# Causal attention's weights and first queries and keys between the last tiles of the ternary feed-forward stage

### What is the reference?

```python
# third stage: tokens are independent of each other
gate, up = bitlinear(x, w_gate), bitlinear(x, w_up)        # act_quant(x) @ ternary weights
x = layernorm(x + bitlinear(fwht(silu(gate) * up), w_down))  # act_quant: per token, by its largest value
# fourth stage: 16 heads of 32, 512 tokens
kqv = x @ Wqkv + bqkv
scores = einsum('bsnh,btnh->bnst', k, q) / sqrt(32)          # one triangle, the rest is -10000
out = einsum('bnkq,bknh->bqnh', softmax(scores, axis=2), v) @ Wo + bo
x = layernorm(x + out)
```

### What does the change do?

A new class `CausalStart` holds what the causal stage needs first: the weights' tiles, the first sequence's transposed input, queries, keys, mask, bias, and their semaphores, laid out in memory that the ternary stage does not use or no longer uses. The ternary stage calls it. Its pipeline ends with step 15; what was left of tiles 13, 14 and 15 is written out in an order of its own, with the calls between. Tile 15 uses the buffers of `z2` for its `y` and `yT`. Six of the eight low parts of weights that VectorE made in group 0 go to GpSimd, and the other two stay with VectorE. In front of the first group two of the four low parts go to GpSimd too. The normalisation of tiles 13 to 15 moves into the causal stage's group 0, and tile 15's statistics too.

```diff
+class CausalStart:
+    PIECES = [(0, 0), (1, 0), (0, 1), (1, 1)] + [(2, c) for c in range(NF)] + [(0, 2), (1, 2), (0, 3), (1, 3)]
+    BY_GPSIMD = [piece for piece in PIECES if piece[0]]
...
+    def w_highs(self, act, n):
+        w, c = self.PIECES[n]
+        act.wait_ge(self.w_loaded[n], 16)
+        act.activation(self.piece(self.wH, w, c), self.piece(self.raw, w, c), ACT.Copy,
+                       scale=self.SCALE if w == 0 else 1.0).then_inc(self.w_high, 1)
...
+    def kv_lows(self, pool, n):
+        w, c = self.PIECES[n]
+        pool.wait_ge(self.w_high, n + 1)
+        pool.tensor_tensor(self.piece(self.wL, w, c), self.piece(self.raw, w, c),
+                           self.piece(self.wH, w, c).bitcast(F32), ALU.subtract).then_inc(self.kv_low, 1)
...
# ternary_ffn, the DMA queue
+            sp.wait_ge(weights.kept, 12)
+            sp.wait_ge(up_ready, CH * TILES)
+            for n in range(4):
+                then.load_weights(sp, n)
+            sp.wait_ge(z_ready, CH * TILES)
+            then.load_bias(sp)
+            for n in range(4, 12):
+                then.load_weights(sp, n)
...
# GpSimd
+            pool.wait_ge(butterfly, 3 * TILES)
+            then.kv_lows(pool, 1)
+            then.masked_above(pool)
+            then.kv_lows(pool, 3)
+            for j in range(2):
+                then.stack(pool, 0, j, 1)
+            for t in (LAST - 2, LAST - 1):
+                norm.root(pool, 0, t)
...
# ScalarE
-            for t in range(-1, TILES + 4):
+                if t == LAST:
+                    for f in range(NF):
+                        then.x_highs(act, f)
+                shift_y(t - 2)
+
+            for t in range(-1, TILES):
                 step(t)
+            for n in range(3):
+                then.w_highs(act, n)
+            keep_yT(LAST - 2)
+            then.warm(act)
+            keep_zT(LAST - 1)
+            keep_y(LAST - 1)
+            keep_zT(LAST)
+            then.w_highs(act, 3)
+            shift_y(LAST - 1)
+            keep_y(LAST)
+            then.high(act, 0, 0, banks[0])
+            keep_yT(LAST - 1)
+            shift_y(LAST)
+            then.high(act, 0, 1, banks[1])
+            keep_yT(LAST)
...
# VectorE
+                if t == LAST:
+                    then.x_lows(dve, 0)
+                    then.x_lows(dve, 1)
+                    round_y(t - 2)
+                    add_down(t - 3)
+                    then.x_lows(dve, 2)
+                    then.x_lows(dve, 3)
+                    then.q_lows(dve, 0)
+                    return
...
+            for n in range(3):
+                butterfly_stage(LAST, n)
+            then.scale_bias(dve)
+            peaks(LAST - 1)
+            norm.statistics(dve, 0, LAST - 3)
+            add_down(LAST - 2)
+            round_y(LAST - 1)
+            peaks(LAST)
+            then.low(dve, 0, 0, banks[0])
+            then.q_lows(dve, 2)
+            round_y(LAST)
+            dve.wait_ge(then.masks, 4)
+            then.low(dve, 0, 1, banks[1])
+            norm.scale(dve, 0, LAST - 3)
+            add_down(LAST - 1)
+            norm.statistics(dve, 0, LAST - 2)
+            norm.statistics(dve, 0, LAST - 1)
+            add_down(LAST)
...
# TensorE
+                if t == LAST:
+                    pe.wait_ge(silu_ready, CH * TILES)
+                    for f in range(NF):
+                        if f >= 2:
+                            pe.wait_ge(z_ready, CH * TILES - 3 + f)
+                        then.turn_x(pe, f)
+                down(t - 3)
...
+            turn_y(LAST - 2)
+            turn_z(LAST - 1)
+            down(LAST - 2)
+            products(LAST - 1)
+            turn_z(LAST)
+            then.project(pe, 0)
+            products(LAST)
+            turn_y(LAST - 1)
+            then.project(pe, 1)
+            down(LAST - 1)
+            turn_y(LAST)
+            down(LAST)
...
# causal_attention
         def _(sp):
+            stack(sp, 0, 0, 0)
+            stack(sp, 0, 1, 0)
             past.over(sp)
-            sp.dma_start(bias[:], qk_bias).then_inc(bias_loaded, 16)
-            for n, (w, c) in enumerate(pieces):
...
         def _(pool):
             past.over(pool)
+            past.norm.root(pool, 0, B * NT - 1)
...
+            for n in (4, 5, 6, 7):
+                first.kv_lows(pool, n)
+            stack(pool, 1, 0, 1)
+            first.kv_lows(pool, 9)
+            stack(pool, 1, 1, 1)
+            first.kv_lows(pool, 11)
...
# VectorE, group 0 of the causal stage
-                if n < 8:
-                    w_lows(n + 4)
+                if n in (4, 6):
+                    first.q_lows(dve, n + 4)
+                if n == 0:
+                    past.norm.statistics(dve, 0, B * NT - 1)
+                if n in (1, 2, 3):
+                    past.norm.scale(dve, 0, B * NT - 4 + n)
...
# TensorE
-            past.over(pe)
...
             score(0)
+            past.over(pe)
```

More of the change, by code:

```diff
@@ L985, in keep_q, with __init__, left, right @@
         act.activation(self.qT[:, t % 2].rearrange("p f n -> p (f n)"), source[:, 0:D], ACT.Copy).then_inc(self.qT_ready, 1)
-def ternary_ffn(nc, block, names, past, start, w_ternary, weights, X, norm_tiles, banks, ident):
+class CausalStart:
+    DH, GH = 32, 4
+    SCALE = DH ** -0.5
+    MASKED = -10000.0
+    PARTS = ((0, 1, 0), (0, 0, 1))
+    PIECES = [(0, 0), (1, 0), (0, 1), (1, 1)] + [(2, c) for c in range(NF)] + [(0, 2), (1, 2), (0, 3), (1, 3)]
+    BY_GPSIMD = [piece for piece in PIECES if piece[0]]
+    def __init__(self, nc, names, begin, top, gpsimd_copies, wqkv, qk_bias, X, banks, ident):
+        m = self.m = Memory(nc, None, names, "causal_start")
+        self.nc, self.begin, self.end, self.top, self.bottom = nc, begin, begin, top, top
+        self.wqkv, self.qk_bias, self.X, self.banks, self.ident = wqkv, qk_bias, X, banks, ident
+        GH = self.GH
+        self.wH, self.wL = self.right("wH", [P, NF, 3 * D]), self.right("wL", [P, NF, 3 * D])
+        self.raw = nc.alloc_sbuf_tensor_at("causal_raw", [P, NF, 3 * D], F32, offset=self.bottom)
+        self.xT = self.right("xT", [P, 2, NF, S])
+        self.qk = self.left("qk", [P, 2, 2, S], F32R)
+        self.bias, self.extra = self.left("bias", [P, 2 * NF]), self.left("extra", [P, NT * GH])
+        self.mask, self.lowest = self.left("mask", [P, P], I32), self.left("lowest", [P, 1])
+        self.neg, self.total = self.left("neg", [P, 2, NT * GH]), self.left("total", [P, 2, NT * GH])
+        self.weight = self.left("weight", [P, (NT - 1) * NT * GH])
+        self.count, self.inverse = self.left("count", [P, NT * GH]), self.left("inverse", [P, NT * GH])
+        self.v_column, self.weightT = self.left("v_column", [P, NF]), self.left("weightT", [P, (NT - 1) * P])
+        self.step_in = self.left("step_in", [P, NT - 1, (NT - 1) * GH])
+        self.end = begin + TernaryStart.SIZE
+        self.qS, self.kS = self.left("qS", [P, 2, GH, S], F32R), self.left("kS", [P, 2, GH, S], F32R)
+        self.w_loaded = [m.sem(f"w_loaded_{n}") for n in range(len(self.PIECES))]
+        self.bias_loaded, self.warmed, self.masks, self.scaled_bias = (
+            m.sem(n) for n in ("bias_loaded", "warmed", "masks", "scaled_bias"))
+        self.w_high, self.q_low, self.kv_low, self.x_turned, self.x_high, self.x_low, self.qk_ready, self.qk_high, self.qk_low = (
+            m.sem(n) for n in ("w_high", "q_low", "kv_low", "x_turned", "x_high", "x_low", "qk_ready", "qk_high", "qk_low"))
+        self.stacked = [[m.sem(f"{x}_stacked_by_sync"), by_gpsimd] for x, by_gpsimd in zip("qk", gpsimd_copies)]
+    def left(self, name, shape, dt=F32):
+        size = -(-int(np.prod(shape[1:])) * 4 // 32) * 32
+        self.end += size
+        return self.nc.alloc_sbuf_tensor_at(f"causal_{name}", shape, dt, offset=self.end - size)
+    def right(self, name, shape):
+        self.bottom -= int(np.prod(shape[1:])) * 4
+        return self.nc.alloc_sbuf_tensor_at(f"causal_{name}", shape, F32R, offset=self.bottom)
+    def room(self, m):
+        m.sbuf("start", [P, self.end - self.begin], U8)
+        m.sbuf("start_weights", [P, self.top - self.bottom], U8, side="right")
+    @staticmethod
+    def piece(tile, w, c):
+        return tile[:, :, w * D + c * P:w * D + (c + 1) * P]
+    def load_weights(self, sp, n):
+        w, c = self.PIECES[n]
+        sp.dma_start(self.piece(self.raw, w, c), self.piece(rows(self.wqkv), w, c)).then_inc(self.w_loaded[n], 16)
+    def load_bias(self, sp):
+        sp.dma_start(self.bias[:], self.qk_bias).then_inc(self.bias_loaded, 16)
+    def w_highs(self, act, n):
[3 more added lines that the diff above has]
+                       scale=self.SCALE if w == 0 else 1.0).then_inc(self.w_high, 1)
+    def q_lows(self, dve, n):
+        w, c = self.PIECES[n]
+        dve.wait_ge(self.w_high, n + 1)
+        dve.scalar_tensor_tensor(out=self.piece(self.wL, w, c), in0=self.piece(self.raw, w, c), scalar=self.SCALE,
```

(222 more changed lines are left out.)

151 lines of the change are left out of this document (37 added, 114 removed).

### What does the profiler show before the change?

How to read it: one execution, slowest core, us unless ns; L and a number is a source line. 1 busy time by engine, 2 the same in 40 slices (tenths; PEclk the granted TensorE clock), 3 DMA queues, 4 the chain that set the end, 5 groups by cost and what they waited for, 6 DMA issues and landing times. The chain is left out here.

```text
span 1795.8 us, 26361 instructions
## 1 busy us (share of the span) xinstructions
PE 1602.3 (89%) x8780; PEld 1128.4 (63%) x8812; DVE 1299.9 (72%) x2362; ACT 937.0 (52%) x1932; POOL 682.0 (38%) x638
## 2 busy tenths in 40 slices
PE   7999998999866999986699989999888989999995
PEld 5788875555424665655466666566557767677774
DVE  6466756666778999995567486684849999866674
ACT  3221236776665656654356366474644555554552
POOL 5034256677422333230232132231322225565563
PEclk9999999999987999998999999999999999999998
DMA  6200028433020000000512112121313100000000
GB/s 211 71 16 9 1 87 219 152 108 95 12 84 1 1 1 1 1 1 24 148 53 70 46 49 69 37 79 46 102 44 117 51 30 1 1 24 0 24 24 24
DMA packets 66849, 95.71 MB, mean 53 GB/s; under 512 B 12177, under 2 KB 28689, under 8 KB 66717
## 3 DMA queue, kind: packets, MB, share of 16 engines
q1 hardware_dynamic: 58460, 80.40, 14.6%
q0 software_dynamic: 6144, 12.60, 2.6%
q10 hardware_dynamic: 2112, 1.05, 0.2%
HBM read 56.25 MB, written 4.19 MB: 34 GB/s over the span
## 5 line engine op out<-in xcount | busy, mean ns | idle before, releaser
L2753 PE MATMUL bank<-fp_xT,fp_weights_values 128*128 128x512 f32 x704 | 187.3, 404 | 11.4 <-DVE fp_gate L2656 9.7
L1568 ACT ACTIVATE causal_probs<-bank,causal_neg 128x512 f32<-128x512 f32 (+3 forms) x256 | 134.1, 530 | 114.8 <-DVE causal_neg L1660 74.6
L2753 PEld LDWEIGHTS bank<-fp_xT,fp_weights_values 128*128 128x128 f32 x704 | 129.9, 190 | 56.8 <-DVE fp_gate L2656 18.0
L2780 PE MATMUL bank<-fp_wd,fp_hT 128*128 128x512 f32 x528 | 133.8, 394 | 4.6 <-DVE X L2678 3.4
L1458 POOL DMA_DIRECT2D causal_qS<-causal_qk x96 | 48.0, 507 | 227.6 <-DVE causal_qk L1618 227.4
L2665 DVE SCALAR_TENSOR_TENSOR fp_up<-bank,fp_weights_scales,fp_up 128x512 f32<-128x512 f32 x132 | 99.1, 751 | 44.7 <-ACT fp_up L2563 35.7
L820 DVE TENSOR_REDUCE heads_neg<-bank 128x1 f32<-128x512 f32 x128 | 86.7, 680 | 58.1 <-PE bank L869 58.0
L782 ACT ACTIVATE heads_probs<-bank,heads_neg 128x512 f32<-128x512 f32 x128 | 88.1, 689 | 77.5 <-DVE heads_neg L820 77.5
L2780 PEld LDWEIGHTS bank<-fp_wd,fp_hT 128*128 128x128 f32 x528 | 98.5, 188 | 29.0 <-issue 6.6
L1032 POOL TENSOR_TENSOR ternary_z<-ternary_z 128x1024 f32<-128x1024 f32 x16 | 37.6, 2353 | 205.8 <-DVE ternary_z L1160 205.8
L1810 PE MATMUL bank<-causal_kS,causal_qS 96*128 96x512 f32 (+3 forms) x256 | 84.4, 382 | 27.4 <-ACT causal_probs L1568 18.1
(11 more groups left out here) (256 smaller groups left out, 4127.6 us busy)
## 6 DMA issues: line engine op xcount, KB each, us to landing
pairs_xd<-X SPq DMA_DIRECT2D x64, 128.0 KB, 2.6
pairs_cd<-in_ctx SPq DMA_DIRECT2D x64, 128.0 KB, 2.7
causal_qS<-causal_qk SPq DMA_DIRECT2D x96, 64.0 KB, 2.8
causal_qS<-causal_qk POOLq DMA_DIRECT2D x96, 64.0 KB, 2.5
causal_kS<-causal_qk SPq DMA_DIRECT2D x96, 64.0 KB, 2.8
causal_kS<-causal_qk POOLq DMA_DIRECT2D x96, 64.0 KB, 2.5
X<-in_x SPq DMA_DIRECT2D x4, 1024.0 KB, 7.5
heads_cT<-in_ctxT SPq DMA_DIRECT2D x4, 1024.0 KB, 6.2
```

The lines of the kernel that those rows point to most:

```text
L1568: act.activation(probs_of(i)[:, h + one], view[:, one], ACT.Exp, bias=neg[:, G % 2, at:at + 1], accum_out=total[:, G % 2, at:at + 1]).then ...
L2753: last = pe.matmul(banks[4 + g][:], values[:, g, n % NI, of], xT[:, part, g], start=part == 0, stop=part == 1)
L2780: last = pe.matmul(banks[t][:], hT[:, n % SLOTS, a, t * P:(t + 1) * P], wd[:, c, i], start=i == 0 and k == 0, stop=i == NI - 1 and k == 2)
```

### How fast was the old version?

| | |
|---|---|
| time, median of 3 runs | 1797.99 us (1797.62 to 1799.31) |
| the profiled execution's own time | 1797.66 us |
| its span | 1795.8 us |
| TensorE busy (PE) | 1602.3 us, 89% |
| VectorE busy (DVE) | 1299.9 us, 72% |
| ScalarE busy (ACT) | 937.0 us, 52% |
| GpSimd busy (POOL) | 682.0 us, 38% |

### What happened to the run time?

The kernel now needs 1.8% less time.

The changed kernel takes 1764.94 us (median of 4 runs, 1760.69 to 1766.61), the kernel before 1797.8 us (4 runs, 1795.42 to 1799.31): a ratio of 0.982, 95% interval 0.9805 to 0.9835. The profiled execution took 1760.69 us, the fastest of the four, with a span of 1758.8 us; before, the span was 1795.8.

The account below looks back on a forecast made before the run. The prediction took the kernel to be bound by latency where the change acts, with no engine full. Gains of 24 us before the first scores and 7 us in groups 0 and 1, together 31, gave 1767 us, range 1757 to 1778.

Parts of the forecast that it names:

- The forecast of the first scores: Ternary tail to the causal stage's first scores: sequence moved into idle time, scores start about 843 instead of 867.26, 24 us.
- The step that was mis-sized: Ternary tail: added work and the overlap of tiles 14 and 15 roughly cancel, so the tail still ends near 842.
- The added work: Tail: about 2 us transposes and 7 to 10 projections on TensorE, about 8 on ScalarE, 5.5 on VectorE.
- The copies: Before the first scores: keys' low part done about 835, copies 6.0 us as before, ending about 841.
- The second gain: Causal groups 0 and 1: six of eight low parts leave VectorE for GpSimd, about 1 us a step, 7 us.
- The way to a slower kernel: Tail: ScalarE waits for all twelve weight pieces, delaying tiles over 30 us; GpSimd holds copies; about 1803 us; slower 0.03.
- The sum: Whole kernel: 24 us up to the first scores and 7 us in groups 0 and 1, together 31 us.

### Why was the prediction right?

- **The main cause** is that the causal stage's first work, a chain of transposes, splits, two projections and copies that ran by itself for 24.9 us between the ternary stage's last down product and the first scores, now runs in the idle time of the ternary stage's last tiles. After the change 1.9 us are left there, and the first scores come 41.7 us behind the last gate and up products instead of 69.9. With the projections and their copies alone put back behind the last down product the kernel took 1778.29 us, and the first scores came after 52.8 us; in a kernel that had only the new order of the tiles, with the transposes and splits out as well, they came after 63.5.

  Not all of the 24.9 us was work. ScalarE stood until the bias had landed and then loaded a table; it took the first transposed input only at 846.24, 3.9 us behind the last down product's end. ScalarE in the kernel before:

```profile
844.84 1.28 ACT L1516 ACT_TABLE_LOAD   x1 [6.98 <-DMA causal_bias<-in_causal_bias]
...
846.24 2.04 ACT L1520 ACTIVATE causal_xT<-bank 128x512 fp32r<-128x512 f32 x4
```

  In the changed kernel this load stands at 805.37, between the tiles.
- **The forecast of the first scores** was 24 us of gain, and 28.1 were measured. The step that was mis-sized concerns the tail, the stretch from the last gate and up products to the end of the last down product. The forecast was that the added work "and the overlap roughly cancel, so that the tail still ends near 842", 45 us behind the last gate and up. The tail ended after 39.9 us. With the new order of tiles and none of the causal stage's work it took 39.1, 5.9 us less than before; 1.7 of these stand in the last down product itself, 3.61 us instead of 5.30, where the granted clock no longer fell to its lower level. The added work, forecast at 2 us of transposes and 7 to 10 of projections on TensorE alone, cost only 0.7 on balance. I had set the added busy time against the gain, although the engines that took it on were waiting. The balance holds a gain of the clock too: TensorE's work in the fuller tail ran at a granted clock of 1.00, against 0.91 with the order alone and 0.85 before.
- **The order of the tiles** is not what makes the kernel faster. Alone it brought 4.4 us (1797.42 to 1792.99). With the causal work in the tail but the tiles in the old order the kernel took 1766.27 us, not separable from 1764.94; the first scores came 3.2 us later.
- **The copies** were taken at the 6.0 us of before and took 6.8 (830.74 to 837.53). The queries' copies now come right before the keys', and the keys' wait for the queue. The changed kernel's SP queue, as its timeline shows:

```profile
827.52 3.76 SPq L1126 DMA_DIRECT2D causal_qS<-causal_qk  x6
831.38 3.73 SPq L1126 DMA_DIRECT2D causal_kS<-causal_qk  x6
```

  The keys' low part was ready at 830.74, and the queue was issuing until 831.28. These copies now end last, at 837.53; the last down product, behind which the program puts the first scores on TensorE, ended at 835.67. So of the 5.1 us that the tail became shorter, 1.9 went into waiting for the copies. By these ends I estimate that faster copies alone could bring up to 1.9 us more, and a shorter tail alone nothing; no run tried either.
- **The second gain**, in groups 0 and 1 of the causal stage's 16, was put at 7 us for taking six of eight low parts (a weight less its rounded high part) from VectorE, and 6.4 were measured. The mechanism was VectorE standing in order behind ScalarE's high part of each weight. With the six put back the kernel took 1771.96 us and the two groups 62.7 us instead of 53.9, so the place of the low parts is worth 8.8 us, with the lower granted clock of that run's group 0 included (0.84, and 0.93 in the changed kernel). The closeness of 7 and 6.4 is partly luck. The forecast took 1.42 us of idle time for each low part, while the waits were 0.60 to 1.43 us in the run with the six put back. It also left out the statistics and normalisation that moved into group 0: with the low parts back on VectorE group 0 takes 32.0 us, 2.2 more than the 29.8 of before. That would fit that work, but the granted clock was lower there than in the kernel before (0.93), and no run separates the two.
- **The way to a slower kernel**, ScalarE standing at its first piece until all twelve had landed, did not come about. In the changed kernel the first three pieces were rounded from 801.34 to 802.99, right behind the tile's shift, and ScalarE did not stand waiting for a piece anywhere in the tail:

```profile
801.34 1.65 ACT L1056 ACTIVATE causal_wH<-causal_raw 128x512 fp32r<-128x512 f32 x3
```

- The sum came out at 31 us and 32.9 were measured by the medians, 34.5 by the profiles in the two stretches, up to the first scores and groups 0 and 1. It is low on the first stretch by 4.1 us and high on the second by 0.6: the mechanism was right, and the tail was mis-sized.

### What carries over to other kernels?

A stage whose last tiles each wait for a maximum, a rounding and a copy has room for the next stage's first chain, and the price is what the added work delays on the path, not its busy time: here two projections of 3.0 us each on TensorE made the tail 0.8 us longer (39.88 us, and 39.05 with them behind it, at a granted clock of 1.00 both times). Move the whole chain up to what the next stage's first product waits for, copies included: half of it brought half. An instruction that waits in order for another engine should go to an engine that has time to wait; here six subtractions of 1.27 us on GpSimd, in place of six of 0.69 us on VectorE, took 8.8 us off.

### What did the runs show of the hardware?

A rounding of a 128x2048 tile on VectorE, which takes about 1.23 us by itself, took 2.15 us where GpSimd's subtraction had begun just before it. First the changed kernel's GpSimd, then its VectorE:

```profile
820.30 1.28 POOL L1068 TENSOR_TENSOR causal_wL<-causal_raw,causal_wH 128x512 fp32r<-128x512 f32 x1
```

```profile
820.69 2.15 DVE L1423 TENSOR_SCALAR ternary_yq<-ternary_y 128x2048 bf16<-128x2048 f32 x1 [0.32 <-ACT ternary_y L1314]
```

From the end of the subtraction (821.58) to the end of the rounding (822.84) are 1.26 us, the rounding's own time: it stood until the other was done. With the order alone, where GpSimd had nothing to subtract, the same rounding took 1.23 us, on VectorE:

```profile
822.86 1.23 DVE L1246 TENSOR_SCALAR ternary_yq<-ternary_y 128x2048 bf16<-128x2048 f32 x1 [0.32 <-ACT ternary_y L1146]
```

The Trainium skill, page "SBUF — State Buffer", section "Who interferes with whom", says that a `tensor_scalar` in a two-port mode and a GpSimd instruction exclude each other for a whole instruction, whoever comes first; the 1.26 us agree. The 0.9 us lost there did not make the tail longer. VectorE then waited 1.09 us for ScalarE's copy of the last tile in any case. With the two projections put behind the tail the rounding was held as long:

```profile
822.17 2.14 DVE L1423 TENSOR_SCALAR ternary_yq<-ternary_y 128x2048 bf16<-128x2048 f32 x1 [0.32 <-ACT ternary_y L1314]
```

The tail of that kernel ended after 39.05 us, no later than the 39.14 with the order alone.

Four GpSimd instructions in a row hold VectorE longer than one. In the changed kernel's group 1, an operation on two elements per partition, 0.17 us elsewhere, lasts to the end of the fourth; GpSimd, then VectorE:

```profile
885.20 4.98 POOL L1751 TENSOR_TENSOR X<-X,causal_o_bias 128x512 f32<-128x512 f32 x4
```

```profile
887.51 2.69 DVE L1853 TENSOR_SCALAR causal_neg<-causal_neg 128x2 f32<-128x2 f32 x1
```

At 1.25 us each (4.98 / 4), it began during the second and was let in at 890.18, behind the fourth. The kernel before shows the same with 2.43 us at this place, so this is no part of the gain.
